# A fused transformer block on one core: attention scores from float32r halves instead of bfloat16 thirds

**Profile.** One profiled execution on the slowest core, in us unless ns is written; L12 is line 12 of the kernel. 1 busy time (PEld: TensorE's weight loads), 2 busy tenths in 40 slices (PEclk: granted clock), 3 DMA queues, 4 the chain that ended last, 5 costly groups with the idle time before them and its releaser, 6 DMA issues. The chain is left out here.

```text
span 729.3 us, 9158 instructions
## 1 busy us (share of the span) xinstructions
PE 630.0 (86%) x3168; PEld 334.0 (46%) x3168; DVE 290.2 (40%) x625; ACT 458.1 (63%) x576; POOL 144.7 (20%) x126
## 2 busy tenths in 40 slices
PE   5999798929999999999999986561199999999992
PEld 1435474512222222222222265461188888888882
DVE  3399858820000000000000058886045656565531
ACT  2343345829998999999999823210167767776651
POOL 5300000000090000000000105667403123321333
PEclk9999999969999999999999999655589999999997
DMA  8340004687896461816430020201394546652222
GB/s 270 112 152 0 1 0 161 130 208 110 173 301 105 67 98 23 121 31 90 68 54 15 8 65 30 88 23 35 116 218 132 159 80 152 153 148 48 30 29 29
DMA packets 48223, 69.88 MB, mean 96 GB/s; under 512 B 6713, under 2 KB 32477, under 8 KB 48142
## 3 DMA queue, kind: packets, MB, share of 16 engines
q1 hardware_dynamic: 38510, 55.57, 32.7%
q0 software_dynamic: 9680, 13.89, 10.0%
HBM read 42.36 MB, written 24.12 MB: 91 GB/s over the span
## 5 line engine op out<-in xcount | busy, mean ns | idle before, releaser
L737 ACT ACTIVATE probs<-scores 128x1024 f32<-128x1024 f32 x256 | 241.3, 1031 | 25.6 <-PE scores L744 17.9
L751 PE MATMUL acc<-probs,vg 128*32 128x512 f32 x1024 | 136.2, 604 | 0.5 <-ACT probs L737 0.5
L721 DVE COPY ost<-acc 128x512 f32<-128x512 f32 x16 | 11.1, 692 | 245.7 <-PE acc L751 245.7
L1317 PE MATMUL ps_h<-xp,w1p 128*128 128x512 f32 x384 | 100.2, 401 | 2.4 <-DVE xp L1189 2.4
L1326 PE MATMUL ps_y<-w2p,hp 128*128 128x512 f32 x256 | 92.7, 396 | 0.8 <-DVE hp L1209 0.8
L1178 POOL DMA_INDIRECT out_rows<-ye,tok x32 | 52.3, 1633 | 145.5 <-DVE ye L1222 138.2
L744 PE MATMUL scores<-group_operands 102*128 102x512 bf16 x256 | 68.2, 391 | 14.7 <-PEq L232 12.9
L1317 PEld LDWEIGHTS ps_h<-xp,w1p 128*128 128x128 f32 x384 | 69.8, 192 | 17.3 <-DVE xp L1189 2.8
L1209 DVE TENSOR_TENSOR hp<-stage,hp 128x512 fp32r<-128x512 f32 x64 | 44.3, 693 | 79.3 <-ACT hp L1258 79.3
L1328 PE MATMUL ps_y<-w2p,hp 128*128 128x256 f32 x256 | 71.9, 281 | 0.0
L1252 ACT ACTIVATE stage<-ps_h 128x512 f32<-128x512 f32 x64 | 38.2, 597 | 52.0 <-PE ps_h L1317 52.0
(11 more groups left out here) (182 smaller groups left out, 762.1 us busy)
## 6 DMA issues: line engine op xcount, KB each, us to landing
raw<-in_w SPq DMA_DIRECT2D x16, 1024.0 KB, 7.5
slot_rows<-xin POOLq DMA_DIRECT2D x8, 520.0 KB, 7.4
xin<-slot_rows SPq DMA_DIRECT2D x8, 520.0 KB, 4.3
q_parts<-xT_sb SPq DMA_DIRECT2D x4, 768.0 KB, 3.5
k_parts<-somaT SPq DMA_DIRECT2D x4, 768.0 KB, 7.9
group_operands<-q_parts SPq DMA_DIRECT2D x24, 128.0 KB
group_operands<-k_parts SPq DMA_DIRECT2D x24, 128.0 KB
qa<-q_parts SPq DMA_DIRECT2D x24, 128.0 KB
```

Source lines behind the costliest of these rows:

```text
L721: v.tensor_copy(ost[i][:, hs], acc[:, hs]).then_inc(evac, 1)
L737: nc.scalar.activation(probs[:, t % 2, h, :], sc[n % 3][:, :], ACT.Exp).then_inc(exped, 1)
L751: last = nc.tensor.matmul(acc[32 * h:32 * h + 32, 512 * half:512 * half + 512], vg[i][:, t, HD * h:HD * h + 32], probs[:, t % 2, h, 512 * ...
L1317: last = nc.tensor.matmul(ps_h[:, n % 2, :], w1p[e % 2][:, u, k, f * P:(f + 1) * P], xp[e % 2][:, w, k * CAP:(k + 1) * CAP], start=(m == 0 ...
```

**Starting point.**

- time, median of three runs: 730.98 us (729.86 to 731.52)
- profiled execution, time and span: 731.01 us, 729.3 us
- TensorE matmuls busy: 630.0 us, 86% of the span
- ScalarE busy: 458.1 us, 63%
- VectorE busy: 290.2 us, 40%
- exponentials of the attention (L737), 256: 241.3 us
- attention, first to last exponential: 161.1 to about 413.9 us
- bytes moved: 69.88 MB

**Task.**

```python
def attention(x, Wqkv, bqkv, r_sigma, Wproj, bproj):      # 2 x 1024 tokens, 256 wide, 16 heads of 16
    q, k, v = heads(x @ Wqkv + bqkv)
    qn = jnp.sum(q * q, axis=-1)
    kn = jnp.sum(k * k, axis=-1)
    dot = jnp.einsum('bhid,bhjd->bhij', k, q)
    dist2 = kn[..., :, None] + qn[..., None, :] - 2.0 * dot
    Kmat = jnp.exp(-dist2 * r_sigma)
    out = jnp.einsum('bhij,bhjd->bhid', Kmat, v)
    out = out.transpose(0, 2, 1, 3).reshape(b, t, DIM)
    return out @ Wproj + bproj

x = x + attention(conditioning(x), ...)      # conditioning: gates, causal averages, a layer norm
x = x + experts(adapter(x), ...)             # adapter with layer norm; router, top 2 of 8 experts, 512 rows each
```

**Change tried.** Queries, keys and norms are split into two parts, each held as float32r, instead of three in bfloat16. The stacked product has 52 rows instead of 102, so two heads are held at once, one from partition 0 and one from partition 64. A score tile now holds two heads with 512 keys each, where it held one head with 1024. There are two score tiles instead of three, three sets of probabilities of half the size instead of two, and the value products are issued in pieces of 256 keys instead of 512. The 512 keys of a half are the outer loop around the eight blocks of 128 tokens, and the accumulator's two halves serve in turn. In block A ScalarE and VectorE each make one pass less for each block of operands. The loops of block B are written out instead of run with a counter, and the weights of the first two experts are loaded in four transfers, one behind the operand loads of each of the groups 3 to 6 (counted from 0). In the part of the diff with the attention's TensorE code only the new lines are shown; the old ones are in the listing above.

```diff
-KQ = 6 * HD + 6
+KQ = 3 * HD + 4
+PAIRS = HG // 2
...
-    q_dram = nc.dram_tensor("q_parts", (3, B * E, T), BF16, kind="Internal").ap()
-    k_dram = nc.dram_tensor("k_parts", (3, B * E, T), BF16, kind="Internal").ap()
-    n_dram = nc.dram_tensor("norm_parts", (3, 2, B * H, T), BF16, kind="Internal").ap()
+    q_dram = nc.dram_tensor("q_parts", (2, B * E, T), F32, kind="Internal").ap()
+    k_dram = nc.dram_tensor("k_parts", (2, B * E, T), F32, kind="Internal").ap()
+    n_dram = nc.dram_tensor("norm_parts", (2, 2, B * H, T), F32, kind="Internal").ap()
...
+        early = right_side(until_c, "group0_operands", [P, 2, PAIRS, T], F32R)
         vals = right_side(until_c, "vals", [P, NG, BT, VW])
-        ones_bf = sbuf(top, "ones_bf", [3, T], BF16)
+        ones_f = sbuf(top, "ones_f", [2, T])
...
-            def split(u):
-
-                dve.wait_ge(part1_ok, u + 1)
-                link(v.tensor_tensor(rest, scaled[:, u % 2], part_of(u, 0), ALU.subtract))
+            def split(kind, b, i):
+
+                u = (b * 2 + (kind == "k")) * CT + i
+                dve.wait_ge(scaled_ok, u + 1)
                 if u >= 4:
                     dve.wait_ge(stored[u % 4], 16 * (u // 4))
-                link(v.tensor_copy(part_of(u, 1), rest))
-                v.tensor_tensor(part_of(u, 2), rest, part_of(u, 1), ALU.subtract).then_inc(split_ok, 1)
+                v.tensor_copy(part_of(u, 0), scaled[:, u % 2]).then_inc(part1_ok, 1)
+                dve.wait_ge(part1_ok, u + 1)
+                v.tensor_tensor(part_of(u, 1), scaled[:, u % 2], part_of(u, 0).bitcast(F32), ALU.subtract).then_inc(split_ok, 1)
                 dve.wait_ge(split_ok, u + 1)
 
             def split_norms(b):
-                dve.wait_ge(nrm_ok, 2 * (b + 1))
-                if b:
-                    dve.wait_ge(nstored, 16 * 4 * b)
-                link(v.tensor_tensor(rest, norms, nparts[:, 0, :], ALU.subtract))
-                link(v.tensor_copy(nparts[:, 1, :], rest))
-                v.tensor_tensor(nparts[:, 2, :], rest, nparts[:, 1, :], ALU.subtract).then_inc(nsplit_ok, 1)
-                dve.wait_ge(nsplit_ok, b + 1)
+                dve.wait_ge(nrm_ok, b + 1)
+                v.tensor_tensor(nparts[:, 1, :], buf(("n", b, 0)), nparts[:, 0, :].bitcast(F32), ALU.subtract).then_inc(nsplit_ok, 1)
...
 
                 u = (b * 2 + (kind == "k")) * CT + i
                 act.wait_ge(full, step[kind, b, i] + 1)
-                if b:
-                    act.wait_ge(full, step["n", b - 1, 0] + 1)
                 bias = col((C_BQ if kind == "q" else C_BK) + i)
                 src = buf((kind, b, i))
-                a(squares[:, 2 * (kind == "k") + i], src, ACT.Square, bias=bias).then_inc(sq_ok, 1)
                 if u >= 2:
                     act.wait_ge(split_ok, u - 1)
                 if kind == "q":
                     a(scaled[:, u % 2], src, ACT.Identity, bias=BQ2[:, i:i + 1], scale=R2).then_inc(scaled_ok, 1)
                 else:
                     a(scaled[:, u % 2], src, ACT.Identity, bias=bias).then_inc(scaled_ok, 1)
-                act.wait_ge(scaled_ok, u + 1)
-                if u >= 4:
-                    act.wait_ge(stored[u % 4], 16 * (u // 4))
-                a(part_of(u, 0), scaled[:, u % 2], ACT.Copy).then_inc(part1_ok, 1)
+                if b:
+                    act.wait_ge(full, step["n", b - 1, 0] + 1)
+                a(squares[:, 2 * (kind == "k") + i], src, ACT.Square, bias=bias).then_inc(sq_ok, 1)
 
...
                 elif kind == "n":
                     if b:
-                        act.wait_ge(nsplit_ok, b)
-                    evacuate(o, nrm_ok, norms, src, ACT.Identity)
-                    if b:
                         act.wait_ge(nstored, 16 * 4 * b)
-                    a(nparts[:, 0, :], src, ACT.Copy).then_inc(nrm_ok, 1)
+                    evacuate(o, nrm_ok, nparts[:, 0, :], src, ACT.Copy)
...
-                    "tr": (hT_ok, CT * b + i + 1), "q": (scaled_ok, 4 * b + i + 1), "k": (scaled_ok, 4 * b + 2 + i + 1),
-                    "n": (nrm_ok, 2 * (b + 1)), "v": (val_ok, 2 * b + i + 1)}[kind]
+                    "tr": (hT_ok, CT * b + i + 1), "q": (sq_ok, 4 * b + i + 1), "k": (sq_ok, 4 * b + 2 + i + 1),
+                    "n": (nsplit_ok, b + 1), "v": (val_ok, 2 * b + i + 1)}[kind]
...
 def place_ones(sp, g, i, qa, ka):
 
-    for dst in (qa[96:99], ka[99:102]):
-        sp.dma_start(dst, g.ones_bf[:, :].unsqueeze(1).to_broadcast([3, HG, T])).then_inc(g.ones_ok[i], 16)
+    for a in range(2):
+        for dst in (qa[64 * a + 50:64 * a + 52], ka[64 * a + 48:64 * a + 50]):
+            sp.dma_start(dst.bitcast(F32), g.ones_f[:, :].unsqueeze(1).to_broadcast([2, PAIRS, T])).then_inc(g.ones_ok[i], 16)
 
 
 def load_operands(sp, g, grp, qa, ka, loaded):
 
-    rows = lambda d, j: d[j, bass.ds(grp * (HG * HD), HG * HD), :].rearrange("(h d) t -> d h t", d=HD)
-    for r, j in enumerate((0, 1, 2, 0, 1, 0)):
-        sp.dma_start(qa[r * HD:(r + 1) * HD, :, :], rows(g.q_dram, j)).then_inc(loaded, 16)
-    for r, j in enumerate((0, 0, 0, 1, 1, 2)):
-        sp.dma_start(ka[r * HD:(r + 1) * HD, :, :], rows(g.k_dram, j)).then_inc(loaded, 16)
-    for kk, dst in ((0, qa[99:102]), (1, ka[96:99])):
-        sp.dma_start(dst, g.n_dram[:, kk, bass.ds(grp * HG, HG), :]).then_inc(loaded, 16)
+    for a in range(2):
+        rows = lambda d, j: d[j, grp * (HG * HD):(grp + 1) * (HG * HD), :].rearrange("(c a d) t -> a d c t", a=2, d=HD)[a]
+        for dst, src, parts in ((qa, g.q_dram, (0, 0, 1)), (ka, g.k_dram, (0, 1, 0))):
+            for r, j in enumerate(parts):
+                sp.dma_start(dst[64 * a + r * HD:64 * a + (r + 1) * HD, :, :].bitcast(F32), rows(src, j)).then_inc(loaded, 16)
+        for kk, dst in ((0, qa[64 * a + 48:64 * a + 50]), (1, ka[64 * a + 50:64 * a + 52])):
+            src = g.n_dram[:, kk, grp * HG:(grp + 1) * HG, :].rearrange("j (c a) t -> a j c t", a=2)[a]
+            sp.dma_start(dst.bitcast(F32), src).then_inc(loaded, 16)
 
 
 def load_values(sp, g, grp, vg, loaded):
 
-    sp.dma_start(vg, g.vals[:, bass.ds(grp, 1), :, :].rearrange("p o t w -> p (o t) w")).then_inc(loaded, 16)
-
-
-def store_group(sp, g, gg, i):
-
-    sp.wait_ge(g.evac, gg * 4 + (EV0 + 2 + 2 * i))
+    sp.dma_start(vg, g.vals[:, grp, :, :]).then_inc(loaded, 16)
+
+
+def store_group(sp, g, grp):
+
+    i = grp % 2
+    sp.wait_ge(g.evac, 2 * grp + 2)
     for h in range(HG):
         row = (i * HG + h) * HD
-        sp.dma_start(g.oT[row:row + HD, bass.ds(gg, 1), :],
-                     g.ost[i][32 * h:32 * h + HD, :].unsqueeze(1)).then_inc(g.ost_out[i], 16)
+        sp.dma_start(g.oT[row:row + HD, grp // 2, :], g.ost[i][32 * h:32 * h + HD, :]).then_inc(g.ost_out[i], 16)
 
 
 def block_b(nc, s, sem, sbuf, g):
 
 
-    qa = [g.qa0, sbuf(s, "qa1", [KQ, HG, T], BF16)[:, :, :]]
-    ka = [g.ka0, sbuf(s, "ka1", [KQ, HG, T], BF16)[:, :, :]]
+    qa = [g.qa0, sbuf(s, "qa1", [P, PAIRS, T], F32R)[:, :, :]]
+    ka = [g.ka0, sbuf(s, "ka1", [P, PAIRS, T], F32R)[:, :, :]]
     vg = [g.vg0, sbuf(s, "vg1", [P, BT, VW])]
-    probs = sbuf(s, "probs", [P, 2, HG, T])
+    probs = sbuf(s, "probs", [P, 3, HG, T // 2])
     ost = g.ost
-    sc = [s.enter_context(nc.psum_tensor(f"scores{i}", [P, T], F32)) for i in range(3)]
-    acc = s.enter_context(nc.psum_tensor("acc", [P, T], F32))
-    STEPS = BT * HG
-    LOADS = 16 * 15
+    sc = [s.enter_context(nc.psum_tensor(f"scores{i}", [P, T], F32)) for i in range(2)]
+    acc = s.enter_context(nc.psum_tensor("acc", [P, 2, T // 2], F32))
+    UNITS = NG * 2 * BT * PAIRS
+    LOADS = 16 * 17
     loaded, ones_ok = g.loaded, g.ones_ok
     scored, exped, pv, evac, ost_out = sem("scored"), sem("exped"), sem("pv_done"), g.evac, g.ost_out
-    PIECES = 2 * BT
-    PV0 = 4
+    unit_of = lambda n: (n // (4 * BT), n // (2 * BT) % 2, n // PAIRS % BT, n % PAIRS)
...
-        for i in range(2):
-            load_expert(sp, g, i, i)
...
+            def load(grp):
+                i = grp % 2
                 load_operands(sp, g, grp, qa[i], ka[i], loaded[i])
                 load_values(sp, g, grp, vg[i][:, :, :], loaded[i])
 
             place_ones(sp, g, 1, qa[1], ka[1])
-            load(1, 1)
+            load(1)
             prefetch(sp)
             sp.wait_ge(g.nstored, 16 * 4 * B)
...
+            for grp in range(NG - 1):
+                if grp + 2 < NG:
+                    sp.wait_ge(pv, 2 * BT * (grp + 1))
+                    load(grp + 2)
+                if 1 <= grp <= 4:
+                    load_expert_half(sp, g, (grp - 1) // 2, (grp - 1) % 2)
+                store_group(sp, g, grp)
...
+            for piece in range(2 * NG):
+                grp, half = piece // 2, piece % 2
+                if grp >= 2:
+                    dve.wait_ge(ost_out[grp % 2], 64 * (grp // 2))
+                dve.wait_ge(pv, BT * (piece + 1))
+                v.tensor_copy(ost[grp % 2][:, 512 * half:512 * half + 512], acc[:, half, :]).then_inc(evac, 1)
...
```

(132 more changed lines are left out.)

**Estimate beforehand.** ScalarE and TensorE were taken to share the attention's limit. Minus 7 us there, plus 1 us for stores at the handover and 2 us given back by the last piece and group waits made 723 us, range 709 to 740.

**Outcome.** Run time went up by 25.6%.

The changed kernel takes 918.03 us (median; 917.53 to 918.91) against 730.98 us before: 1.256 times as long, with a 95% interval of 1.254 to 1.258. The forecast of 723 us, and its range, missed by far.

The account below looks back on a forecast made before the run.

Parts of the forecast that it names:

- TensorE needs 0.42 us for scores and 0.53 us for values, 0.95 us for each tile: Attention: TensorE's estimated cost per tile with overlapping scores, 0.95 us in all, just about ScalarE's 0.943 us.
- Minus 7 us in the attention: Attention: 256 tiles at 0.96 us are 246 us against some 253 us, with waits for probabilities and values taken away.
- Products on 64 rows of the array, one set from row 0 and one from row 64, overlap and their weight loads come in pairs: Attention scores: two heads in one tile stream in half the time, with a float32 weight load of 0.19 us, not 0.10.
- The passes saved in block A hide behind the projections: Before the attention: ScalarE and VectorE lose one pass each per operand block, taken to hide behind the float32 projections.
- The larger stores cost 1 us at the handover: Handover before the attention: 0.8 MB more stores, up to 3 us, partly paid by an earlier start; put at plus 1 us.
- The smaller last piece and the missing waits between groups give back 2 us: Attention: the last piece being smaller and the group waits being gone were put at 2 us given back.
- The strongest way to the other side: Attention: two score buffers expose weight loads, short products and turns; tile 1.03 us, not 0.95, kernel 741 us; slower given 0.21.

**Why the prediction was wrong.**

**The main cause.** The changed kernel's TensorE stays at the lower clock, 0.50 (1.2 GHz), for the whole attention, where it had 0.99 before. A tile of 128x1024 exponentials then costs TensorE 1.735 us; ScalarE needs 0.943 us and waits. 256 such tiles make the attention 441 us long (160.1 to 600.8 us) instead of 253 us (161.1 to 413.9 us), and these 188 us, less the 0.9 us by which it starts earlier, are the whole difference of the two spans (916.1 and 729.3 us). It is shown by a kernel that differs from the changed one only in the order of instructions: with both value pieces of 256 keys issued in a row after two score tiles, TensorE turns between the two kinds of work once for two tiles instead of once for each; the clock rose to 1.00 some 8 us after the first score product (158.1 to 166.3 us) and the kernel took 730.65 us.

**Why it never climbed.** Both kernels enter the attention at 0.50, after a handover in which TensorE is all but idle. In the kernel before the clock rose at 164 us, towards the end of 4.7 us of back-to-back score products. In the changed one TensorE goes, after its first score tiles, into its order of one score tile, four value products, one score tile, and each turn costs time: ahead of the scores a pair of weight loads of 0.29 us, and ahead of the values some 0.16 us (one piece takes 1.01 us, two in a row take 1.86 us). From that order the clock did not rise in 440 us. It rose at about 600.7 us, when the last scores were done and the remaining value products ran without a turn. A long run of scores is not needed: with two score tiles and then all their value products in turn, the clock rose at 166.3 us with pieces of 256 keys and at 168.0 us with pieces of 512. Whether it is the uncovered weight loads at the turns or something else that comes with a turn, no run separates. The changed kernel's order holds the high clock, though: with the value products in pieces of 512 keys for the first 48 tiles only, and the changed kernel's own pieces from there on, the clock stayed at 1.00 to the end of the attention and the kernel took 731.65 us. So it is a trap at the entry: the same instructions in the same order run at either clock, depending on the one that they start from.

The Trainium skill ("TensorE: Matmul & The Clock Gate", Part 1, "What's actually happening") says that the throttled clock is the default and that activity releases it. This trace agrees on the default, 0.50 after the idle handover. On the release the measurement decides: work without any wait for another engine need not bring it, as in 420 us at 0.50 the profile shows TensorE busy for 420 us.

**What it is not.** A third score tile changed nothing (917.68 us, 0.50): TensorE wasn't waiting for tiles. Taking both score products of a tile from the same rows, so that they can't overlap, made it slower (1028.65 us, still 0.50; the second head's own scores are left out there): the overlap didn't cause the low clock and saves 0.42 us for each tile at that clock. Float32r, the 52 rows and the overlap are all there in the kernel with pieces of 512 keys, which had the clock at 1.00 and took 734.00 us. Products that kept TensorE at 1.00 up to the attention did not help (915.72 us): the clock fell again while only the first score tiles were in work.

Point by point:

- *TensorE needs 0.42 us for scores and 0.53 us for values, 0.95 us for each tile.* This is the step that failed. It took the high clock of the kernel before for granted, and worked a per-tile cost out of it; measured 1.735 us (0.73 us and 1.01 us). The forecast of 723 us missed the measured 918 us by 195 us. The low clock makes up 187 us of these, the distance from the kernel before. Even at 1.00 it was a little low: 0.43 us and 0.57 us, 1.00 us for each tile, since the value products pay their turn for every 256 keys instead of for every 512.
- *Minus 7 us in the attention.* With the clock high there was nothing of the sort, and this is the other part of the miss: the three kernels that had the high clock took 730.65 to 734.00 us, against 731.81 and 734.04 us for the kernel before on the same chips. From the first to the last exponential's start the attention took 254.6 us with pieces of 512 keys (161.0 to 415.6 us) and 254.6 us with both small pieces in a row (158.9 to 413.5 us), against about 252 us before (161.1 to 412.9 us). ScalarE's waits for value products went, and waits for scores took their place: 12.6 us idle between 164 and 416 us with pieces of 512 keys, 11.5 us in the kernel before. With three probability buffers and only two score tiles the wait has moved; it hasn't gone. TensorE's one wait for the load of the values, 1.6 us before, does not appear in the kernel with pieces of 512 keys.
- *Products on 64 rows of the array, one set from row 0 and one from row 64, overlap and their weight loads come in pairs.* Right: 0.29 us for the pair of loads at the low clock, 0.19 us at the high one, as estimated, and 0.73 us against 1.15 us without the overlap.
- *The passes saved in block A hide behind the projections.* Right: VectorE is busy 94.3 us instead of 106.2 us and ScalarE 57.5 us instead of 67.8 us in the first 149 us, with TensorE at 131 us in both.
- *The larger stores cost 1 us at the handover.* Not resolved: the first exponential came 0.9 us earlier, at 160.1 us, but in the kernels tried with the same code ahead of it it came anywhere from 158.9 to 161.1 us. The stores did not make the stretch heavier: 281 GB/s in 11 us are 3.1 MB, against 3.0 MB before (250 GB/s in 12 us).
- *The smaller last piece and the missing waits between groups give back 2 us.* Of the smaller last piece nothing is seen: what follows the attention takes 315.3 us, and took 315.4 us.
- *The strongest way to the other side: exposed weight loads and turns make a tile cost 1.03 us, and the kernel takes 741 us.* It named the turns, the right weakness, but priced them at the high clock: 10 us above the kernel before, where 187 us were measured, with the clock that the turns kept low.

What stays open is what exactly the clock asks for. The runs, each of the tried kernels once, show in which orders of work it rose and in which it did not; they give no rule for it.

**What to carry to other kernels.**

Before pricing a TensorE stage at the high clock, ask in which order it opens and at which clock it enters: the attention here came after an idle stretch and started at 0.50, and where it turned between two kinds of small products at every tile it stayed there, for 440 us and at 188 us of cost. Group the work of one kind (two score tiles, then all their value products), at least in the opening; here the order alone made the difference between 918 and 731 us. And when TensorE appears 100% busy while the engine it feeds waits, read the granted clock of that stretch first.

**What the runs showed of the hardware that was not expected.**

- The same order of instructions ran at 1.00 for over 200 us and at 0.50 for 440 us, depending on the clock at which it began its regular part.
- Work that keeps the array streaming for longer in each tile isn't safe either: without the overlap of the score products a tile takes 2.16 us (1.15 us of scores, 1.01 us of values), with the same turns, and the clock is 0.50 throughout the attention.
- The high clock can be lost in a sparse opening: in the kernel that entered the attention at the high clock it was 1.00 up to 158 us and 0.56 from 158 to 161 us, with TensorE 1.55 us busy in the 3 us before and 2.00 us in these. No single idle gap of TensorE there was longer than 1.5 us.
- During 2.4 us of value products without a turn, at the very end of its attention, the changed kernel got the clock back (0.50 up to 600.6 us, 1.00 from 600.8 us). A stretch without a turn doesn't bring it back at once everywhere: in the kernel without the overlap such value products ran for 3.6 us at the end, from 708.5 us, all at 0.50.
- The profile's busy time says nothing of such a loss: 420.0 us of 420 us busy at 0.50, against 95.6 us of 100 us at 1.00 for 1.7 times the tiles.
